# Smaller causal masks, an earlier second tile and a new order of steps in a two-layer attention and expert kernel

## What was changed

- The `max` step of layer 1 works on three units of one shape: the first diagonal tile, the second diagonal tile and the full tile under the diagonal, each 128 queries by 128 keys for 4 heads and two maps. Before, the second 128 queries were taken against all 256 keys, two heads at a time. The maxima of the full tile are kept apart (`nmaxf`) and merged in `minus`.
- `qa` and `ka` get two more rows for each map; their product adds the mask where the last 64 keys of a tile meet its first 64 queries. The mask matmuls cover only the two 64 by 64 blocks on the diagonal, and only in the diagonal units.
- Layer 0 picks its two experts on the logits; the sum of the softmax comes later, in `inner0`.
- The second tile of `x` is fetched ahead of the feed-forward weights. The tile for the first chunk's layer 0 probabilities lies in `gt`, and so on. The mask constants are made later on GpSimd.
- The end of `out0` (the transposes of the feed-forward product and what follows them) is a step of its own, `back0`.
- `PROGRAM` is a new list.

```diff
-KROWS = TERMS + 3
+MROWS = TERMS + 2
+KROWS = MROWS + 3
...
-PROGRAM = order("""
-    load/0 load/1 norm0/0 scale0/0 turn0/0 keys0/0 router0/0 inner0/0 scores0/0 norm0/1 picks0/0 probs0/0 hidden0/0
-    hidden1/0 scale0/1 turn0/1 keys0/1 router0/1 out0/0 inner0/1 scores0/1 picks0/1 norm1/0 scale1/0 probs0/1 turn1/0
-    router1/0 queries1/0 load/2 choose1/0 hidden0/1 keys1/0 store/0 weights1/0 hidden1/1 wb/0 setup/0 norm0/2 scale0/2
-    gate/0 up/0 out0/1 turn0/2 norm1/1 gate/1 fetch/0/0 wb/1 values1/0 max/0/0/0/0 ...
+PROGRAM = order("""
+    load/0 load/1 norm0/0 scale0/0 turn0/0 keys0/0 norm0/1 router0/0 inner0/0 picks0/0 scores0/0 scale0/1 hidden0/0
+    turn0/1 probs0/0 keys0/1 router0/1 inner0/1 hidden1/0 scores0/1 out0/0 setup/0 back0/0 norm1/0 load/2 scale1/0
+    picks0/1 probs0/1 hidden0/1 norm0/2 turn1/0 queries1/0 keys1/0 hidden1/1 router1/0 scale0/2 store/0 out0/1
+    fetch/0/0 turn0/2 choose1/0 back0/1 keys0/2 max/0/0/0/0 weights1/0 max/0/0/0/1 max/0/0/0/2 wb/0 max/0/0/1/0
+    max/0/0/1/1 wb/1 max/0/0/1/2 gate/0 ...
...
-        p0_of = [r["ha"][:, 0:2 * CHUNK].rearrange("p (n q) -> p n q", q=SEQ) for r in room_of]
+        p0_of = [room[:, 0:2 * CHUNK].rearrange("p (n q) -> p n q", q=SEQ)
+                 for room in (gt[:, :, :].rearrange("p n t -> p (n t)"), room_of[1]["ha"], room_of[0]["ha"], room_of[0]["ha"])]
...
             sp.dma_start(vo_room, t["wvo"]).then_inc(s_vo_in, 16)
+            steps(PROGRAM[1:2])
...
-            steps(PROGRAM[1:])
+            sp.wait_ge(s_masks_ready, N_MASKS)
+            sp.wait_ge(s_rooms, 3)
+            for dst, rows in ((qa, early_query), (ka, late_key)):
+                for m in range(2):
+                    row = m * HALF + TERMS
+                    sp.dma_start(dst[row:row + 2, :, :, :].rearrange("r b h q -> r (b h) q"),
+                                 rows[:, :].unsqueeze(1).to_broadcast([2, CB * HEADS, SEQ])).then_inc(s_room_rows, 16)
+            steps(PROGRAM[2:])
...
                     last.then_inc(s_zt_ps, 1)
+                elif name == "back0":
                     pe.wait_ge(s_zt_sb, at(c, "zt_sb", 1))
                     for k in range(TILES):
                         last = nc.tensor.transpose(two[:, k * P:(k + 1) * P], hb_of[side(c)][:, 0, k * P:(k + 1) * P], ident[:, :])
...
-            def scores(pair, b, row, cols, stat, move, rows, h0, tile0, width):
+            def scores(pair, b, row, cols, stat, move, rows, h0, tile0, width, masked):
                 per = 512 // cols
-                masked = stat is qa
                 s = [pairs[pair][:, m, :].rearrange("p (h c) -> p h c", c=cols) for m in range(2)]
                 if masked:
                     for part in range(2):
+                        keys = slice(part * HALF, (part + 1) * HALF)
                         for m in range(2):
                             half = slice(m * HALF, (m + 1) * HALF)
-                            late = mask_h[half, 1 - m + part, part * HALF:P]
-                            mm(s[m][:, :, cols - P + part * HALF:cols], ident_h[half, 1 - m + part, :],
-                               late.unsqueeze(1).to_broadcast([HALF, per, P - part * HALF]),
+                            mm(s[m][:, :, keys], ident_h[half, 1 - m + part, :],
+                               mask_h[half, 1 - m + part, keys].unsqueeze(1).to_broadcast([HALF, per, HALF]),
                                start=(part == 0), stop=False, skip_group_check=True)
...
-                    if u == 0:
-                        last = scores(pair_of(step), b, 0, P, qa, ka, TERMS, GH * g, 0, P)
-                    else:
-                        last = scores(pair_of(step), b, P, SEQ, qa, ka, TERMS, GH * g + 2 * (u - 1), 0, SEQ)
...
+                    if (c, b, g, u) == (0, 0, 0, 0):
+                        pe.wait_ge(s_room_rows, ROOM_ROWS_IN)
+                    query, key = ((0, 0), (P, P), (P, 0))[u]
+                    last = scores(pair_of(step), b, query, P, qa, ka, MROWS, GH * g, key, P, u < 2)
...
+            def masks():
+                mask(pool.memset(ident_h[:, :, :], 0.0))
+                mask(pool.memset(mask_h[:, :, :], 0.0))
+                mask(pool.memset(late_key[:, :], 1.0))
+                mask(pool.memset(early_query[:, :], MASKED))
+                pool.wait_ge(s_masks_ready, 4)
+                mask(pool.affine_select(out=ident_h[:, :, :], in_=ident_h[:, :, :], compare_op=ALU.not_equal, fill=1.0, base=-HALF,
+                                        pattern=[[HALF, 3], [-1, P]], channel_multiplier=1))
+                mask(pool.affine_select(out=mask_h[:, :, :], in_=mask_h[:, :, :], compare_op=ALU.is_ge, fill=MASKED, base=-HALF,
+                                        pattern=[[HALF, 3], [-1, P]], channel_multiplier=1))
+                mask(pool.affine_select(out=late_key[:, :], in_=late_key[:, :], compare_op=ALU.is_ge, fill=0.0, base=-HALF,
+                                        pattern=[[1, SEQ]], channel_multiplier=-P))
+                mask(pool.affine_select(out=early_query[:, :], in_=early_query[:, :], compare_op=ALU.is_ge, fill=0.0, base=0,
+                                        pattern=[[1, SEQ]], channel_multiplier=-P))
+                pool.wait_ge(s_masks_ready, N_MASKS - 2)
+                mask(pool.affine_select(out=late_key[:, :], in_=late_key[:, :], compare_op=ALU.is_ge, fill=0.0, base=P - 1,
+                                        pattern=[[-1, SEQ]], channel_multiplier=P))
+                mask(pool.affine_select(out=early_query[:, :], in_=early_query[:, :], compare_op=ALU.is_ge, fill=0.0, base=HALF - 1,
+                                        pattern=[[-1, SEQ]], channel_multiplier=P))
...
-                    link(V.reduce_max(lmax_of[side(c)][:, :], logit_of[side(c)][:, :, :], AX))
-                    V.tensor_tensor(logit_of[side(c)][:, :, :], logit_of[side(c)][:, :, :], wide(lmax_of[side(c)][:, :], E0), ALU.subtract).then_inc(s_lsub, 1)
+                    for k in range(TILES):
+                        ins = V.max(top_of[side(c)][:, k, :], logit_of[side(c)][:, k, :])
+                    link(ins)
+                    V.tensor_tensor(lexp_of[side(c)][:, :, E0:], top_of[side(c)][:, :, 0:2],
+                                    top_of[side(c)][:, :, 0:1].to_broadcast([P, TILES, 2]), ALU.subtract)
+                    V.tensor_tensor(lexp_of[side(c)][:, :, 0:E0], logit_of[side(c)][:, :, :],
+                                    top_of[side(c)][:, :, 0:1].to_broadcast([P, TILES, E0]), ALU.subtract).then_inc(s_lsub, 1)
                 elif name == "router0":
-                    dve.wait_ge(s_lexp_done, at(c, "lexp_done", 1))
-                    link(V.reduce_sum(lsum_of[side(c)][:, :], lexp_of[side(c)][:, :, :], AX))
-                    link(V.reciprocal(lsum_of[side(c)][:, :], lsum_of[side(c)][:, :]))
-                    link(V.tensor_tensor(lexp_of[side(c)][:, :, :], lexp_of[side(c)][:, :, :], wide(lsum_of[side(c)][:, :], E0), ALU.mult))
-                    for k in range(TILES):
-                        ins = V.max(top_of[side(c)][:, k, :], lexp_of[side(c)][:, k, :])
-                    link(ins)
-                    for k in range(TILES):
-                        ins = V.max_index(topi_of[side(c)][:, k, :], top_of[side(c)][:, k, :], lexp_of[side(c)][:, k, :])
+                    for k in range(TILES):
+                        ins = V.max_index(topi_of[side(c)][:, k, :], top_of[side(c)][:, k, :], logit_of[side(c)][:, k, :])
                     link(ins)
                     link(V.tensor_copy(topf_of[side(c)][:, :, :], topi_of[side(c)][:, :, 0:2]))
                     for j in range(2):
@@ -1188,8 +1226,6 @@
                                               topf_of[side(c)][:, :, j:j + 1].to_broadcast([P, TILES, E0]), ALU.is_equal)
                     link(ins)
                     link(V.tensor_tensor(pick_of[side(c)][:, 1, :, :], pick_of[side(c)][:, 1, :, :], pick_of[side(c)][:, 0, :, :], ALU.subtract))
-                    link(V.tensor_tensor(hvs_of[side(c)][:, :], top_of[side(c)][:, :, 0], top_of[side(c)][:, :, 1], ALU.add))
-                    link(V.tensor_scalar(hvs_of[side(c)][:, :], hvs_of[side(c)][:, :], 0.5, None, ALU.mult))
                 elif name == "inner0":
@@ -1198,6 +1234,13 @@
                         V.tensor_tensor(um_of[side(c)][:, j, :, :].rearrange("p c (e r) -> p (c e) r", r=R0),
                                         one.rearrange("p (g r) -> p g r", r=R0),
                                         wide(pick_of[side(c)][:, j, :, :].rearrange("p c e -> p (c e)"), R0), ALU.mult).then_inc(s_um_done, 1)
+
+                    dve.wait_ge(s_lexp_done, at(c, "lexp_done", 1))
+                    V.reduce_sum(lsum_of[side(c)][:, :], lexp_of[side(c)][:, :, 0:E0], AX)
+                    link(V.tensor_tensor(hvs_of[side(c)][:, :], lexp_of[side(c)][:, :, E0], lexp_of[side(c)][:, :, E0 + 1], ALU.add))
+                    link(V.reciprocal(lsum_of[side(c)][:, :], lsum_of[side(c)][:, :]))
```

(78 more changed lines are left out.)

44 lines of the change are left out of this document (24 added, 20 removed).

## The program it belongs to

```python
# layer 0: attention with one wide query/key product, then 2 of 8 low-rank experts
scores = jnp.einsum('bqd,bkd->bqk', q, k) / jnp.sqrt(jnp.asarray(k.shape[-1], q.dtype))
scores = jnp.where(causal[None, :, :], scores, -jnp.inf)
att = jax.nn.softmax(scores, axis=-1)
...
logits = jnp.einsum('bsd,ed->bse', hidden_states, gate_w) + gate_b
scores = jax.nn.softmax(logits, axis=-1)
top_v, top_i = jax.lax.top_k(scores, TOP_K)
val_sum = top_v.sum(axis=-1)
...
gate = count * val_sum
h = jax.nn.relu(inter)                       # inter = x wi + bi + (x A_e) B_e
out = out + gate[..., None] * (jnp.einsum('bsf,df->bsd', h, wo) + bo)

# layer 1: differential attention, 16 heads with two maps of 8 features each
A1 = jnp.where(causal, jnp.einsum('bhnd,bhmd->bhnm', Q1, K1) * scaling, -jnp.inf)
A2 = jnp.where(causal, jnp.einsum('bhnd,bhmd->bhnm', Q2, K2) * scaling, -jnp.inf)
attn = jax.nn.softmax(A1, axis=-1) - lam * jax.nn.softmax(A2, axis=-1)
O = jnp.einsum('bhnm,bhmd->bhnd', attn, V)
...
# then 8 of 32 experts of inner width 64 by sigmoid weights, and a shared one
routed = jnp.einsum('te,eth->th', w_full, down)
```

## The kernel as it stood

| | before |
|---|---|
| median of 3 runs | 533.67 us (528.33 to 536.59) |
| the profiled execution, its own time | 529.14 us |
| its span | 527.1 us |
| TensorE busy (PE) | 482.0 us, 91% |
| VectorE busy (DVE) | 398.0 us, 76% |
| ScalarE busy (ACT) | 286.7 us, 54% |
| GpSimd busy (POOL) | 264.5 us, 50% |
| chain that ended last, by engine | PE 63%, DVE 16%, issue 6%, POOL 5%, DMA 4% |

### Profiler output for the unedited kernel

How to read it: one execution, slowest core, us unless ns; L and a number is a source line. 1 busy time by engine, 2 the same in 40 slices (tenths; PEclk the granted TensorE clock), 3 DMA queues, 4 the chain that set the end, 5 groups by cost and what they waited for, 6 DMA issues and landing times.

```text
span 527.1 us, 8723 instructions
## 1 busy us (share of the span) xinstructions
PE 482.0 (91%) x3104; PEld 234.7 (45%) x3104; DVE 398.0 (76%) x796; ACT 286.7 (54%) x456; POOL 264.5 (50%) x223
## 2 busy tenths in 40 slices
PE   3898798589998999999999999999999999999995
...
DVE  2326387788987888677999888569988988977674
...
PEclk9999799889999999999999999999999999999999
...
GB/s 281 295 1 0 44 116 156 131 100 45 1 164 141 100 87 81 5 60 62 103 137 158 14 136 65 44 21 42 159 117 90 86 124 42 40 85 40 74 8 41
DMA packets 49627, 46.04 MB, mean 87 GB/s; under 512 B 6352, under 2 KB 39216, under 8 KB 48944
## 3 DMA queue, kind: packets, MB, share of 16 engines
...
## 4 chain that ended last, share of the span: by engine, by line
PE 63%; DVE 16%; issue 6%; POOL 5%; DMA 4%; SPq 3%; ACT 3%; DVEq 0%; POOLq 0%; ACTq 0%
PE bank L763 8%; PE bank L775 8%; PE bank L754 7%; PE scores L795 6%; PE bank L850 4%; PE scores L789 4%; DVE nmax L1302 3%; DVE h L1274 3%; SPq L540 2%; POOL gb L1098 2%; PE scores L690 2%; PE scores L681 2%; PE scores L728 2%; PE scores L684 2%; DMA wb<-wt_scratch 2%
## 5 line engine op out<-in xcount | busy, mean ns | idle before, releaser
L1098 POOL TENSOR_TENSOR gb<-gb,wb 128x512 f32<-128x512 f32 x64 | 83.4, 1303 | 119.7 <-ACT gb L1005 111.4
L1302 DVE TENSOR_REDUCE nmax<-scores 128x4 f32<-128x1024 f32 (+1 forms) x96 | 114.3, 1217 | 20.0 <-PE scores L795 19.6
L1020 ACT ACTIVATE pk<-scores 128x1024 f32<-128x1024 f32 x96 | 95.8, 1023 | 28.2 <-PE scores L795 27.9
L1091 POOL TENSOR_SCALAR_AFFINE_SELECT pk<-pk 128x512 f32<-128x512 f32 (+1 forms) x96 | 82.2, 861 | 45.2 <-ACT pk L1020 44.6
L1002 ACT ACTIVATE gt<-bank,bgh 128x512 f32<-128x512 f32 (+1 forms) x68 | 46.8, 688 | 61.6 <-PE bank L754 49.0
L763 PE MATMUL bank<-xnt,wu 128*128 128x512 f32 x128 | 68.3, 616 | 1.1 <-DVE h L1281 1.1
L754 PE MATMUL bank<-xnt,wg 128*128 128x512 f32 x128 | 68.2, 615 | 0.9 <-ACT gb L1005 0.9
L775 PE MATMUL bank<-h,wd 128*128 128x512 f32 x128 | 68.5, 625 | 0.1
L1274 DVE SCALAR_TENSOR_TENSOR h<-gt,gb 128x512 f32<-128x512 f32 x64 | 56.7, 885 | 10.9 <-POOL gb L1098 10.6
L1281 DVE SCALAR_TENSOR_TENSOR h<-bank,bu,h 128x512 f32<-128x512 f32 x64 | 48.1, 751 | 16.2 <-PE bank L763 14.5
L789 PE MATMUL scores<-mask_h,ident_h 64*128 64x256 bf16 (+2 forms) x384 | 38.4, 279 | 10.1 <-DVE nmax L1302 8.4
...
## 6 DMA issues: line engine op xcount, KB each, us to landing
...
```

The lines of the kernel that those rows point to most:

```text
L1020: A(dst.rearrange("p (h m) q -> p m h q", m=2), pairs[pair_of(step)][:, :, :].rearrange("p m (h q) -> p m h q", q=cols), ACT.Exp, scale=SC ...
L1091: pool.affine_select(out=dst, in_=dst, compare_op=ALU.is_ge, fill=0.0, base=0, pattern=[[0, heads], [1, P]], channel_multiplier=-1).then_i ...
L1098: pw(gb[:, c % 2, :], gb[:, c % 2, :], wb[:, k % 2, j % 2, :], ALU.mult).then_inc(s_ga_done, 1)
L1302: V.tensor_reduce(dst, src, AX, ALU.max, negate=True).then_inc(s_nmax_done, 1)
```

## Forecast, written ahead of the run

The prediction took TensorE to bound the kernel wherever rows are dense, with only the opening loose. From 533.67 us it took 7 us for the masks and 5 us for the opening: 521.7, forecast 522 us, range 512 to 531.

## On the chip

Change in run time: -3.8%.

The changed kernel takes 511.98 us (median of four runs, 510.22 to 512.56), the kernel before 533.77 us in the same comparison (528.33 to 536.59). The medians differ by 21.8 us. The ratio is 0.9619, with a 95% interval of 0.9543 to 0.9695, which is about 20 us. Some executions fall in a slower state (here 536.59 us); medians in this document count all runs, ratios and intervals only those outside it.

What follows compares the result with a forecast made beforehand.

Steps and rivals of the forecast that it cites:

- faster by over 2%: The forecast's likeliest case for the whole kernel's time, chance 0.53, against 0.42 for within 2% and 0.05 for slower.
- The masks save 7 us, nearly one for one.: Row-maximum products: smaller causal masks save TensorE 0.21 us in each of 32 groups, 7 us off the end.
- TensorE is busy 49 of 50 us: Stretch of 200 to 250 us: TensorE busy 49.22 of 50 us, so removed matmuls shorten the end almost one for one.
- The opening gives back 5 us.: Opening: earlier tile load, router and moved matmuls recover 5 us of TensorE's idle and slow-clock time.
- three stretches: Three 20 us stretches of the opening with TensorE idle 5.8, 4.2 and 5.7 us, the clock lower in two.
- The second tile's earlier load: Opening: fetching the second tile earlier was one of three sources of the 5 us gain, without its own size.
- The rival: VectorE and the new order undo half the mask saving, the opening gains nothing: about 530 us; no separate chance given.

## Afterwards

### Why the prediction was right and where it failed

The time was forecast at 522 us, with a range of 512 to 531, and faster as the likeliest case. It came out at 511.98 us, 0.02 us under the lower end of that range, and both terms of the sum were wrong in size: 7 us from the masks were nothing, and 5 us from the opening were 18 us. The errors have opposite signs. That "faster by over 2%" came true is luck as far as the masks go, since the larger of its two reasons did not hold.

**The main cause of the outcome is the new order of steps in the opening.** In the kernel before, layer 1's first `score` product, which needs the first sequence's maxima, starts at 123.49 us; in the changed one at 105.27 us. From there to the end both take the same (403.6 and 404.7 us). With the old list put back into the changed kernel, and all its other parts kept, the time was 533.04 us against 532.93 us for the kernel before. So the gain comes with the list, and the other parts together are worth nothing without it. The list needs one of them, the earlier load of the second tile (below). Whether it also needs the router that picks on the logits, or the end of the feed-forward as a step of its own, was not tried.

**"The masks save 7 us, nearly one for one."** The step that failed is the second half. TensorE does the smaller masks in less time: with the wide masks back in the changed kernel it was busy 4.8 us more in the last 404 us, which hold 27 of the 32 groups, or 0.18 us a group where 0.21 us was forecast. But that kernel took 511.21 us, the changed one 511.98 us. The small masks alone in the kernel before gave 534.29 us against 532.93 us, with an interval that leaves them a gain of 1.1 us at most. So the term is about 0 us, not 7. The inference was from "TensorE is busy 49 of 50 us" to "a matmul less shortens the end". It was drawn from the stretch of 200 to 250 us, and applied to steps that lie in others: in the changed kernel the 50 us ending at 200 and at 400 us have TensorE busy 47.3 and 45.6 us, and VectorE 44.3 and 44.6 us. There a maximum costs VectorE 1.22 us and TensorE about 0.45 us with its mask, and the time that TensorE saved became idle time: 20.6 us instead of 14.7 us. The waits that grew are for VectorE's results, together 14.4 us instead of 9.2 us. Halving the reductions, which left TensorE's work as it was, shortened the same part of the kernel by 4.8 us. That shows VectorE has a share in the pace; what sets the rest of these 404 us, which no edit here moved by more than 5 us, stays open.

**"The opening gives back 5 us."** The forecast took it from 15.7 us of idle TensorE and about 5 us of slow clock in three stretches. The place was right. The size was not; the opening gave 18.2 us. TensorE's idle time ahead of that first product fell from 29.5 to 17.8 us, that is 11.7 us. The other 6.5 us is less busy time. With the wide masks under the new list, where the matmuls are the same as before, TensorE was busy 475.9 us in all instead of 482.0 us, at a granted clock of 0.97 instead of 0.93 ahead of that product, and 1.0 us of its work had moved behind the product (389.0 us busy there instead of 388.0 us). By these clocks about 4 us of the less busy time are the clock's (an estimate: 0.07 of 94.0 us less 0.03 of 86.8 us). The forecast summed the loose stretches one by one and took a quarter of them. It did not follow the chain through them.

The chain has two parts. Up to the first maxima the changed kernel wins 10.0 us (they start at 78.9 us instead of 88.8 us). Of the steps there, only the second tile's load and the key product were put back one at a time, and which of the others win the time stays open. From the first maxima to the first `score` product it wins 8.3 us, and there the traces show how. In the kernel before, the experts' token weights are sent behind 24 transfers of queries and keys, land 9.59 us later, and hold GpSimd, which holds VectorE's expert step. The next maxima stand behind that step in VectorE's order, and TensorE stands 5.33 us. The new list fetches first and puts the expert steps behind the maxima. TensorE's idle time there fell from 9.6 to 2.3 us. With the weights' transfers and the expert steps moved back around the first fetch and among the maxima, the kernel took 524.50 us, 12.5 us more, with TensorE waits of 8.7 and 4.6 us on VectorE. That edit acts on both parts: it also holds back the end of the second tile's layer 0 and starts the first fetch 11.2 us later, and the shares are not told apart.

The Trainium skill, page "PSUM — Partial Sum Buffer", section "Engine vs sequencer instructions", says that the queues of ScalarE, VectorE and GpSimd are strict first in, first out. The traces agree: in the kernel before, a maximum whose products had ended at 97.8 us was begun at 102.24 us, behind an expert step for which VectorE had stood 3.08 us; and with the late load of the second tile, expert picks stood behind that tile's statistics for 14.51 us.

**"The second tile's earlier load" was named as a gain, and it is a condition.** Under the old list it was worth nothing, together with all other parts of the change. With the new list and the load put back behind the weights, the kernel took 524.57 us, 12.6 us more: the new list has that tile's statistics on VectorE ahead of the first tile's expert picks, and VectorE stood 14.51 us until the tile landed. The Trainium skill, page "DMA: Bandwidth & Descriptors", section "Rules for kernel authors", advises to issue a transfer early and to wait on its semaphore late. Here the list waits early, at 12.8 us, and the trace agrees with the first half of the advice: with the late issue that wait lasted 14.51 us.

**The early key product** was not in the forecast, and looks like the cause in the traces, since the parts of the keys are sent off by 66.8 us instead of 75.1 us. Put 6.1 us later it cost 1.6 us (513.58 us), which is within the noise. It is a small part at most.

**The rival** was that VectorE and the new order take back half of the mask saving, at 530 us. Waits for VectorE did take back the mask saving, in full and not by half, but the opening gained where the rival had it gain nothing.
